# Mixture-of-experts block on one core: four row buffers with loads two blocks ahead, batched root mean squares, residual sum on another engine

### What does this kernel compute?

```python
h = layernorm(x) * (1 + cb) + sb          # x here is "x1", h is "h2"
h = h + attention(rmsnorm(h, g1), wq, wk, wv, wo)
# experts, on xf = rmsnorm(h, g2):
probs = softmax(xf @ gate)                 # 4 experts
w, idx = top_k(probs, 2); w = w / sum(w)
for e in range(4):
    hid = silu(xf @ w1[e]) * (xf @ w3[e])  # 256 -> 768
    y = y + comb[:, e:e+1] * (hid @ w2[e]) # 768 -> 256
x = x + gb * (h + y)
```

### Which lines change?

In `out_projection`, loads of the base rows go two ahead and not one; x1 gets a buffer for all tokens and its loads are issued beside those of the base rows; the last multiplication and addition (`rest`) move from GpSimd to VectorE, one chunk behind. In `dispatch`, the root mean squares are made in three batches (chunks 0-1, 2-4, 5-7), all ahead of the scatters, and the scaling of chunk c + 2 on VectorE and its transposes on TensorE move behind the ranking of chunk c and behind its positions. In `experts`, four row buffers take the place of two, and the rows of block b + 2 are loaded where those of b + 1 were.

```diff
@@ out_projection
-            x1 = s.sb("x1", [P, 2, TPC, D])
+            x1 = s.sb("x1", [P, NT, D]) if rest_gain is not None else None
...
-                    with sp.Fori(0, NCH) as c:
-                        sp.dma_start(X[:, tiles(c), :], by_tile(base_dram)[:, tiles(c), :]).then_inc(loaded, 16)
-                        wait_apart(sp, loaded, c * 16 + 16)
+                    for c in range(NCH):
+                        if c >= 2:
+                            sp.wait_ge(loaded[c % 2], 16 * (c // 2))
+                        sp.dma_start(X[:, tiles(c), :], by_tile(base_dram)[:, tiles(c), :]).then_inc(loaded[c % 2], 16)
+                        if rest_gain is not None:
+                            if c >= 2:
+                                sp.wait_ge(x1_in[c % 2], 16 * (c // 2))
+                            sp.dma_start(x1[:, tiles(c), :], by_tile(x1_dram)[:, tiles(c), :]).then_inc(x1_in[c % 2], 16)
                     if rest_gain is not None:
-                        for c in range(NCH + 1):
-                            if c < NCH:
-                                if c >= 2:
-                                    sp.wait_ge(placed, 16 * (c - 1))
-                                sp.dma_start(x1[:, c % 2, :, :], by_tile(x1_dram)[:, tiles(c), :]).then_inc(x1_in, 16)
-                                sp.wait_ge(x1_in, 16 * (c + 1))
-                            if c >= 1:
-                                sp.wait_ge(based, c)
-                                sp.dma_start(by_tile(out[0:T, :])[:, tiles(c - 1), :], x1[:, (c - 1) % 2, :, :]).then_inc(placed, 16)
+                        for c in range(NCH):
+                            sp.wait_ge(based, c + 1)
+                            sp.dma_start(by_tile(out[0:T, :])[:, tiles(c), :], x1[:, tiles(c), :]).then_inc(placed, 16)
...
@@ out_projection, VectorE (was on GpSimd)
+                    def rest(c):
+                        dve.wait_ge(added, c + 2)
...
+                        nc.vector.tensor_tensor(gain_out[:, :, :], X[:, tiles(c), :], row_bcast(rest_gain, TPC), ALU.mult).then_inc(gained, 1)
+                        dve.wait_ge(gained, c + 1)
+                        dve.wait_ge(x1_in[c % 2], 16 * (c // 2 + 1))
+                        nc.vector.tensor_tensor(x1[:, tiles(c), :], x1[:, tiles(c), :], gain_out[:, :, :], ALU.add).then_inc(based, 1)
...
+                    for c in range(NCH):
...
+                        period(c)
+                        if rest_gain is not None and c:
+                            rest(c - 1)
@@ dispatch
+        RMS_OF = (0, 2, 5, NCH)
...
+                    def rms(n):
+                        a, b = RMS_OF[n] * TPC, RMS_OF[n + 1] * TPC
+                        pool.wait_ge(squared, b)
...
                     rms(0)
-                    rms(1)
...
+                    rms(1)
+                    rms(2)
                     for c in range(NCH):
-                        if c + 2 < NCH:
-                            rms(c + 2)
                         pool.wait_ge(combined, c + 1)
                         pool.wait_ge(placed, c + 1)
                         scatter(c, 0)
...
@@ dispatch, ScalarE
-                    squares(0)
-                    squares(1)
+                    for c in range(RMS_OF[2]):
+                        squares(c)
                     turn_out(0)
+                    turn_out(1)
+                    for c in range(RMS_OF[2], NCH):
+                        squares(c)
...
@@ dispatch, VectorE
                     for c in range(NCH):
+                        choose(c)
+                        split_low(c)
                         if c + 2 < NCH:
                             norm(c + 2)
-                        choose(c)
-                        split_low(c)
                         position(c)
@@ dispatch, TensorE
                     for c in range(NCH):
-                        if c + 2 < NCH:
-                            turn(c + 2)
                         if c + 1 < NCH:
                             gate_logits(c + 1)
                         positions(c)
+                        if c + 2 < NCH:
+                            turn(c + 2)
@@ experts
+        INS = 4
+        AHEAD = INS - 2
...
-            block_in = s.sb("block_in", [P, 2, TPC, RW])
+            block_in = s.sb("block_in", [P, INS, TPC, RW])
...
                         if b >= 2:
-                            sp.wait_ge(weighed, TPC * (b - 1))
-                            sp.wait_ge(summed, 16 * TPC * (b - 1))
+                            sp.wait_ge(rows_in, 16 * b)
+                        if b >= INS:
+                            sp.wait_ge(weighed, TPC * (b - INS + 1))
+                            sp.wait_ge(summed, 16 * TPC * (b - INS + 1))
...
+                    for b in range(1, AHEAD):
+                        load_rows(b)
                     for n in range(LAST):
-                        if n % HB == 1 and n // HB + 1 < NB:
-                            load_rows(n // HB + 1)
+                        if n % HB == 1 and n // HB + AHEAD < NB:
+                            load_rows(n // HB + AHEAD)
```

More of the change, by code:

```diff
@@ L909, in out_projection @@
             gain_out = s.sb("gain_out", [P, TPC, D])
-            x1 = s.sb("x1", [P, 2, TPC, D])
-            x1_in, gained, based, placed = s.sem("x1_in"), s.sem("gained"), s.sem("based"), s.sem("placed")
+            x1 = s.sb("x1", [P, NT, D]) if rest_gain is not None else None
+            loaded, x1_in = ([s.sem(f"{n}{i}") for i in range(2)] for n in ("loaded", "x1_in"))
+            gained, based, placed = s.sem("gained"), s.sem("based"), s.sem("placed")
             ps_t = [s.ps(f"ps_t{n}", [P, KD, CHUNK]) for n in range(2)]
             ps_o = [s.ps(f"ps_o{n}", [P, TPC, D]) for n in range(2)]
-            w_in, loaded, staged, turned, aT_ready = s.sem("w_in"), s.sem("loaded"), s.sem("staged"), s.sem("turned"), s.sem("aT_ready")
+            w_in, staged, turned, aT_ready = s.sem("w_in"), s.sem("staged"), s.sem("turned"), s.sem("aT_ready")
             product, taken, added, stored = s.sem("product"), s.sem("taken"), s.sem("added"), s.sem("stored")
@@ L946, in period @@
                         nc.gpsimd.tensor_copy(As[:, par, :, :], A[:, tiles(c), :]).then_inc(staged, 1)
[L948 to L966, removed]
+                    by_pairs(pool, period, NCH)
                 @block.scalar
@@ L979, in _, with period @@
                 def _(dve):
-                    def period(c, par, whole):
+                    def period(c):
                         dve.wait_ge(product, c + 3)
-                        dve.wait_ge(added, c + 1)
                         if gain is not None:
-                            nc.vector.tensor_tensor(gain_out[:, :, :], ps_o[par][:, :, :], row_bcast(gain, TPC), ALU.mult).then_inc(taken, 1)
+                            nc.vector.tensor_tensor(gain_out[:, :, :], ps_o[c % 2][:, :, :], row_bcast(gain, TPC), ALU.mult).then_inc(taken, 1)
                             dve.wait_ge(taken, c + 3)
-                            dve.wait_ge(loaded, c * 16 + 16)
+                            dve.wait_ge(loaded[c % 2], 16 * (c // 2 + 1))
                             nc.vector.tensor_tensor(X[:, tiles(c), :], gain_out[:, :, :], X[:, tiles(c), :], ALU.add).then_inc(added, 1)
                         else:
-                            dve.wait_ge(loaded, c * 16 + 16)
-                            nc.vector.tensor_tensor(X[:, tiles(c), :], ps_o[par][:, :, :], X[:, tiles(c), :], ALU.add).then_inc(added, 1)
+                            dve.wait_ge(loaded[c % 2], 16 * (c // 2 + 1))
+                            nc.vector.tensor_tensor(X[:, tiles(c), :], ps_o[c % 2][:, :, :], X[:, tiles(c), :], ALU.add).then_inc(added, 1)
+                    def rest(c):
+                        dve.wait_ge(added, c + 2)
+                        if c:
+                            dve.wait_ge(based, c)
+                        nc.vector.tensor_tensor(gain_out[:, :, :], X[:, tiles(c), :], row_bcast(rest_gain, TPC), ALU.mult).then_inc(gained, 1)
+                        dve.wait_ge(gained, c + 1)
+                        dve.wait_ge(x1_in[c % 2], 16 * (c // 2 + 1))
+                        nc.vector.tensor_tensor(x1[:, tiles(c), :], x1[:, tiles(c), :], gain_out[:, :, :], ALU.add).then_inc(based, 1)
                     dve.nop().then_inc(added, 1)
@@ L994, in _ @@
                         dve.nop().then_inc(taken, 2)
-                    by_pairs(dve, period, NCH)
+                    for c in range(NCH):
+                        if gain is not None and c:
+                            dve.wait_ge(added, c + 1)
+                        period(c)
+                        if rest_gain is not None and c:
+                            rest(c - 1)
+                    if rest_gain is not None:
+                        rest(NCH - 1)
                 @block.tensor
@@ L1079, in _ @@
                 def _(pool):
[L1080 to L1084, removed]
+                    def rms(n):
```

(29 more changed lines are left out.)

### What did one profiled run look like?

How to read it: one execution, slowest core, us unless ns; L and a number is a source line. 1 busy time by engine, 2 the same in 40 slices (tenths; PEclk the granted TensorE clock), 3 DMA queues, 4 the chain that set the end, 5 groups by cost and what they waited for, 6 DMA issues and landing times. The chain is left out here.

```text
span 4431.8 us, 84016 instructions
## 1 busy us (share of the span) xinstructions
PE 3978.8 (90%) x32776; PEld 1994.1 (45%) x32776; DVE 3373.7 (76%) x7119; ACT 2615.0 (59%) x2999; POOL 446.9 (10%) x318
## 2 busy tenths in 40 slices
PE   6899999999999999589999999999999644887777
PEld 4643333333333335454333333333333344766666
DVE  6799999999999971679999999999996023444443
ACT  2237777777777775214777777777777421333332
POOL 4400000000000000430000000000000144111112
PEclk8869999999999999777999999999999865888888
DMA  4651121122111001540221111111101232334442
GB/s 151 142 67 27 37 45 23 30 51 42 30 30 27 16 13 53 178 106 10 54 58 44 34 31 38 39 27 39 27 17 31 79 120 87 93 94 96 97 97 43
DMA packets 150330, 257.69 MB, mean 58 GB/s; under 512 B 22210, under 2 KB 77890, under 8 KB 149059
## 3 DMA queue, kind: packets, MB, share of 16 engines
q1 hardware_dynamic: 135938, 233.89, 21.0%
q0 software_dynamic: 14016, 18.62, 2.5%
HBM read 192.92 MB, written 80.61 MB: 62 GB/s over the span
## 5 line engine op out<-in xcount | busy, mean ns | idle before, releaser
L747 ACT ACTIVATE att_prob<-att_sT 128x1024 f32<-128x1024 f32 (+3 forms) x2304 | 2196.8, 954 | 838.1 <-PE att_sT L847 418.8
L773 DVE TENSOR_REDUCE att_part_max<-att_s_max 128x1 f32<-128x512 f32 x3584 | 2200.0, 685 | 51.8 <-PE att_s_max L832 41.7
L832 PE MATMUL att_s_max<-att_K,att_Q 48*128 48x512 f32 (+3 forms) x4608 | 1710.3, 452 | 45.5 <-DMA att_K<-k_dram 29.7
L847 PE MATMUL att_sT<-att_Q,att_K 50*128 50x512 f32 (+3 forms) x4608 | 1645.1, 432 | 0.0
L868 PE MATMUL att_o_acc<-att_prob,tok_b 128*17 128x256 f32 (+1 forms) x17408 | 1339.3, 380 | 1.1 <-ACT att_prob L747 1.1
L832 PEld LDWEIGHTS att_s_max<-att_K,att_Q 48*128 48x128 f32 x4608 | 734.3, 192 | 935.1 <-DVE att_part_max L773 616.0
L847 PEld LDWEIGHTS att_sT<-att_Q,att_K 50*128 50x128 f32 x4608 | 693.7, 185 | 122.3 <-issue 105.7
L868 PEld LDWEIGHTS att_o_acc<-att_prob,tok_b 128*17 128x17 f32 x17408 | 289.1, 95 | 683.1 <-issue 332.8
L770 DVE CUSTOM_DVE_ANT_0 att_masked_s<-att_s_max,mask_q 128x128 f32<-128x128 f32 (+3 forms) x1024 | 448.2, 487 | 89.1 <-PE att_s_max L832 70.6
L946 POOL COPY out_As<-tok_a 128x1024 f32 (+1 forms) x16 | 16.5, 1038 | 3090.7 <-PEq L1021 3073.9
L1515 PE MATMUL moe_ps<-moe_YT,Wh 128*128 128x512 f32 x912 | 305.4, 418 | 2.4 <-DVE moe_YT L1416 2.4
(11 more groups left out here) (174 smaller groups left out, 2912.6 us busy)
## 6 DMA issues: line engine op xcount, KB each, us to landing
att_Q<-q_dram SPq DMA_DIRECT2D x384, 128.0 KB, 3.9
moe_raw<-w_all SPq DMA_DIRECT2D x102, 384.0 KB, 3.8
att_K<-k_dram SPq DMA_DIRECT2D x192, 128.0 KB, 4.2
sorted_dram<-pads SPq DMA_DIRECT2D x40, 528.0 KB, 5.0
q_dram<-qkv_parts SPq DMA_DIRECT2D x32, 512.0 KB, 3.3
moe_block_in<-sorted_dram SPq DMA_DIRECT2D x19, 528.0 KB, 3.9
k_dram<-qkv_parts SPq DMA_DIRECT2D x16, 512.0 KB, 2.8
att_K<-k_dram SPq DMA_DIRECT2D x192, 32.0 KB, 1.9
```

The lines of the kernel that those rows point to most:

```text
L747: nc.scalar.activation(prob[:, u % 2, 2 * p:2 * p + 2, off:CHUNK], sT[p][:, :, off:CHUNK], ACT.Exp, scale=DH ** -0.5).then_inc(exp_done, 1)
L773: nc.vector.reduce_max(part_max[:, n % 2, h, j, b:b + 1], bank[i % BANKS][:, 0:w], AX.X).then_inc(item_taken, 1)
L832: nc.tensor.matmul(out[:, 0:w], Q[MAX_ROWS, n % QSLOTS, h, j * P:(j + 1) * P], K[MAX_ROWS, slot, kh(h), 0:w], start=True, stop=True).then_ ...
L847: mm = nc.tensor.matmul(sT[p][:, h % 2, off:CHUNK], K[SCORE_ROWS, slot, kh(h), at:at + P], Q[SCORE_ROWS, n % QSLOTS, h, off:CHUNK], start= ...
```

### What were the times without the change?

| what | value |
|---|---|
| time, median of 3 runs | 4440.45 us (4437.04 to 4442.45) |
| the profiled execution, its own time | 4433.64 us |
| its span in the profile | 4431.8 us |
| TensorE matmul busy over the span | 3978.8 us, 90% |
| VectorE busy | 3373.7 us, 76% |
| ScalarE busy | 2615.0 us, 59% |
| GpSimd busy | 446.9 us, 10% |
| DMA queue q1 | 135938 packets, 233.89 MB, 21.0% of 16 engines |

### Did it help?

| what | before | after |
|---|---|---|
| median | 4441.04 us (4437.04 to 4442.45, 4 runs) | 4176.55 us (4173.15 to 4188.36, 4 runs) |
| span of the profiled execution | 4431.8 us | 4174.2 us |
| out_projection, second call, by first issues | 93.4 us | 49.3 us |
| dispatch | 151.0 us | 98.7 us |
| experts, to the end | 693.3 us | 531.6 us |

The stages' parts of the two spans are 44.1, 52.3 and 161.6 us. They are read from the first instruction of each stage in the timelines (3494.53, 3543.85 and 3642.57 us after; 3494.15, 3587.52 and 3738.53 us before).

The account below looks back on a forecast made before the run. TensorE was to bound experts at 27.2 us a block, transfers out_projection at roughly 50 us, and dispatch to take 109 us. Gains of 137, 43 and 42 us sum to 222: 4440 - 222 = 4218 us, range 4190 to 4258.

Parts of the forecast that it names:

- experts 137: Experts, 17 blocks: the row-load wait goes and no slice runs at a low clock; 145 us at most, 137 taken.
- out_projection 43: Out_projection: GpSimd's 26 us wait and its 45.4 us of work give way to transfers, roughly 50 of 93 us.
- dispatch 42: Dispatch: VectorE's 12 us wait for a root mean square behind eight scatters goes; 109 us expected, 42 less.
- the bound put under a block: Experts: TensorE bounds a block at 27.2 us, six slices at 4.21 us and 1.97 us of transposes, against 35.8.
- the deduction from 145 to 137: Experts: 145 us was the most for 17 blocks; 137 was taken, noting that block 1 still waits for late scatters.
- the slices after a wait ran at a low clock: Experts: the rest of the gain is that no slice runs at a low clock after a wait; 0.88 granted in the stage.
- the wait for the scatter: Experts: row load waits for the scatter of the block before last, 7.4 us idle a block; four buffers remove it.
- 10.5 us a chunk in place of 18.9: Dispatch: without the wait for the root mean square, some 10.5 us a chunk are left where 151 / 8 = 18.9 were.
- The delay of the first exponential: Dispatch: the squares put ahead delay the first exponential by some 8 us.
- The bound that the prediction named, the transfers: Out_projection: with loads side by side and VectorE at about 1.2 us an operation, transfers bound it at roughly 50 us.
- A term at nothing: Whole kernel: the change acts only in the last 940 us of the span, so no gain was counted earlier.
- The way to slower: Experts: TensorE granted 0.6 takes 707 us, 99 more than 608; with 85 saved elsewhere, 4454 us; chance of slower 0.02.

### Why the prediction named the main causes and fell short in size

The kernel became faster, 4441.04 to 4176.55 us. The forecast was 4218 us, 222 less, from three stages: experts 137, out_projection 43 and dispatch 42, with a range from 4190. The measured gain of 264.5 us lies beyond it. The traces give 161.6, 44.1 and 52.3 us for the three, and 4.9 us for a fourth place that the forecast put at nothing.

**The main cause: experts, 162.8 us, forecast 137.** With the new experts stage alone in the kernel before the time was 4279.08 us against 4441.88. Before, TensorE waited about 7.2 us in each of 17 blocks for the next block's rows, 122.0 us in all, because their load was issued only after a scatter of the block before last; after, it waits for none of these and is busy for 444.55 of 445 us. This part of the forecast held.

**The step that failed** is the bound put under a block. The prediction summed six slices at 4.21 us and 1.97 us of transposes to 27.2 us, and called the gain that follows, 145 us, the most there could be. The 1.97 us was measured just behind the wait that the change takes away, where the granted clock was 0.50 (1.2 GHz). Without the wait the same eight transposes take 0.87 us, and a block 26.15 us. The missing 1.05 us times 17 are 18 us; the other 8 us are the deduction from 145 to 137, for which no row stood. The prediction did see that the slices after a wait ran at a low clock; it didn't apply this to the transposes, which run first.

That the clock is a cost of its own was shown by keeping the wait and filling it with idle work: 56 needless transposes a block made the kernel before faster by 33.8 us (4408.11 us), with a granted clock of 1.00 in the stage and the real transposes at 1.09 us. So 0.88 of the 1.10 us that a block's transposes lost is the clock, and the last 0.22 us goes with the pause ahead of them. Between the transposes of blocks 1 and 18 the kernel before took 607.6 us and the kernel after 447.6: 160.0 us less, 122.0 of them waits and 38 faster work, half of it the transposes and half the first products behind them (3.9 us in the mean, then 2.79). The Trainium skill, page "TensorE: Matmul & The Clock Gate", section "What's actually happening", has the array at half clock after idling and at full clock only after activity; the trace agrees, with 0.50 behind the waits and 0.99 over the stage without them.

**What made the load early enough** was not told apart. The prediction gave the load about a block more and let the wait for the scatter go, as one effect. It is the lead that counts: with three buffers and loads one block ahead no load waits for a scatter of an earlier block, and the time was 4223.44 us, 46.9 us above the change's; with three buffers and loads two blocks ahead the queue waits 118.9 us for scatters, and the time was 4175.06 us, the same as with four. One block of lead without the wait gives about 116 of the 162.8 us (125 of 161.6 by the stage's length in the traces), the second block of lead the rest: with one block of lead a load lands up to 2.7 us after TensorE wants it. That the fourth buffer is idle was not foreseen.

**Dispatch, 53.5 us, forecast 42.** The stage alone gave 4388.39 us against 4441.88. The cause held: the wait of VectorE for root mean squares fell from 64.1 to 6.1 us, and with it the wait of GpSimd's scatters for VectorE, from 66.9 to 6.7 us. The pace was mis-sized. The prediction put 10.5 us a chunk in place of 18.9, a mean over unlike chunks (22.0 us apart at first, 5.8 at the end); VectorE then went at 8.62 us, and the stage ended with GpSimd, whose 48 scatters run for 66.7 us without a wait. The forecast looked only at the scaling's wait, and the change also puts TensorE's transposes of a later chunk behind the positions, so that VectorE's wait for these fell from 16.5 to 3.8 us. The delay of the first exponential was 5.1 us (13.8 us into the stage before, 18.9 after), not 8. What each of the two orderings is worth was not run apart.

**Out_projection, 44.1 us in its second call, forecast 43.** The size was right. With the multiplication and addition back on GpSimd the time was 4193.72 us, so the engine is worth about 17 us, and the loads issued early the other 27. The bound that the prediction named, the transfers, held only in part: the DMA engines are busy for 0.99 of the first 26.5 us, the last load is issued at 3517.11, and over the rest it is VectorE that works nearly without a pause, 16.76 of 18.8 us. That this came to the same 50 us is partly luck. The two stretches of the kernel after:

```profile
3494.50:3521.00 26.50, 24.67 (x130) 22.30 (x131) 14.06 (x10) 6.08 (x6) 9.35 (x8) 0.89 0.99 317
3521.00:3539.80 18.80, 12.12 (x65) 10.48 (x62) 16.76 (x15) 2.02 (x2) 0.00 (x0) 0.95 0.61 210
```

The Trainium skill, page "GPSIMD Engine Reference", section "3.1 Elementwise — side-by-side cycle accounting", puts GpSimd's tensor_tensor at about twice VectorE's time; the traces agree, with 2.35 us against 1.23 us for 128x1024.

**A term at nothing.** The prediction placed the whole change in the last 940 us of the span. The new order of the loads also acts in the first call of out_projection, half a kernel earlier, which went from 50.3 to 45.4 us. This closes the count: taking the gains of experts and dispatch run alone from 264.5 leaves 48.2 us, and the two calls give 49.0.

**The way to slower** (a lower granted clock once TensorE works without pauses) didn't happen: the clock rose from 0.88 to 0.99.

### What carries over to other kernels?

A duration read right behind a wait carries the clock of that wait: before it goes into a lower bound, look at the granted clock of its stretch, and take the same work from a stretch at full clock where there is one. A load needs a lead, in time, of its issue's queueing plus its transfer under the traffic of the new schedule; more buffers help only as far as they give that lead, and one wait in the queue costs nothing if the lead covers it. Where an engine's in-order queue holds two chains (root mean squares behind scatters, a row load behind weight pieces), ask what stands ahead in the queue, not only what the instruction waits for. A mean over the chunks of a stage (18.9 us here) can stand for none of them (22.0 and 5.8), and once the slow hand-over between two engines is gone, the stage's length is that of the engine with the most work left. Where a shared routine is changed, count every call of it.

### What did the runs show of the hardware?

- Needless work made a kernel faster: with 1008 extra fp32 transposes of 128x128 (6.27 us for 56) in waits of 7 us the granted clock of the stage was 1.00 and not 0.88, and the time fell by 33.8 us. Over 6.2 us in which TensorE did nothing but these transposes the granted clock was 1.00.
- The length of a pause alone didn't tell what the clock did next. In the kernel with three buffers and one block of lead the first products took 4.29 us behind a pause of 1.91 us, and 2.75 us behind one of 2.31. Behind the pause of 1.91 us the transposes were still fast, and the granted clock fell to 0.63 over the products that follow. The stretches of this kernel: the end of a block with the pause, the transposes, the first products.

```profile
3898.00:3902.90 4.90, 2.99 (x20) 2.52 (x18) 3.02 (x5) 2.07 (x4) 3.09 (x2) 1.00 1.00 261
3902.90:3904.00 1.10, 1.10 (x9) 1.10 (x10) 0.38 (x1) 0.00 (x0) 0.00 (x0) 0.91 1.03 251
3904.00:3908.30 4.30, 4.30 (x15) 3.38 (x14) 0.00 (x0) 0.00 (x0) 0.00 (x0) 0.63 0.41 106
```

- The same load of 528 KB took 5.7 us from issue to landing (median of 19) in the kernel after, where the scatters ran beside it, and 3.8 us where the queue had waited for the scatter to end, with three buffers and two blocks ahead (3.9 in the kernel before).
- GpSimd issued an indirect scatter of 128 rows every 1.27 us (0.96 us and a pause of 0.30), so by estimate 48 of them take at least 61 us; they took 66.7, since some lasted 1.9 us.
